# A decoder layer on eight cores: the eps of every norm moved into the variance aggregate as a third statistics triple

### What does this kernel compute?

```python
x = x + attn(_layernorm(x), ...)        # inside: 5 mixed inputs, w/k/v/r/g, wkv6 recurrence,
                                        # then a norm per head of 64 channels:
    yh = y.reshape(B, T, N, HEAD)
    mean = yh.mean(-1, keepdims=True)
    var = yh.var(-1, keepdims=True)
    yn = (yh - mean) / jnp.sqrt(var + 1e-05 * N)      # N = 2 heads
    return (yn.reshape(B, T, C) * gamma + beta) * g @ Wo.T
x = x + xattn(_layernorm(x), ctx, mask, ...)
x = x + ffn(_layernorm(x), router_w, bias, ...)       # top 4 of 16 experts, 2 shared ones
```

### What was edited?

The two statistics arrays get nine columns in place of six. At the start VectorE presets columns 6 to 8 of every row to the triple (0, 0, eps times the number of elements) by four memsets, and waits for them once, ahead of the first `bn_stats`. `bn_stats` writes columns 0 to 5 as before, and `bn_aggr` folds all nine, so that its variance contains eps. The `tensor_scalar` that added eps, its output (ve, gve) and its semaphore are gone: GpSimd waits for `bn_aggr` and reads the variance from mv or gmv, with a stride of two. Of those additions there were six for the layer norms and two for the head norm.

```diff
--- before.py
+++ after.py
@@ -126,9 +126,8 @@
         mask = sb("mask", [P, MK])
         wffn = sb("wffn", [P, EX, 3 * C])
 
-        stats = sb("stats", [P, NLN, 6])
+        stats = sb("stats", [P, NLN, 9])
         mv = sb("mv", [P, NLN, 2])
-        ve = sb("ve", [P, NLN])
         rstd = sb("rstd", [P, NLN])
         neghalf = sb("neghalf", [P, NLN])
         xn = sb("xn", [P, NLN, C])
@@ -160,9 +159,8 @@
         dsum = sb("dsum", [P, NK, NH])
         at = sb("at", [P, NK, NH, P])
         at2 = sb("at2", [P, NH, P])
-        gst = sb("gst", [P, NK * NH, 6])
+        gst = sb("gst", [P, NK * NH, 9])
         gmv = sb("gmv", [P, NK * NH, 2])
-        gve = sb("gve", [P, NK * NH])
         grs = sb("grs", [P, NK * NH])
         y = sb("y", [P, NK, C])
         z = sb("z", [C, S])
@@ -213,7 +211,7 @@
             sem(n) for n in ("d_xmix", "d_early", "d_proj", "d_gate", "d_ints", "d_post", "d_ctx", "d_out"))
         d_w = [sem(f"d_w{k}") for k in range(EX // WCH)]
         init_p, init_v, mask_done = sem("init_p"), sem("init_v"), sem("mask_done")
-        ln_st, ln_mv, ln_ve, ln_xn = sem("ln_st"), sem("ln_mv"), sem("ln_ve"), sem("ln_xn")
+        ln_st, ln_mv, ln_xn, eps_set = sem("ln_st"), sem("ln_mv"), sem("ln_xn"), sem("eps_set")
         ln_rstd = sem("ln_rstd")
         mix_pe, mixT_done, xx_done = sem("mix_pe"), sem("mixT_done"), sem("xx_done")
         own_pe, own_done, dx_done = sem("own_pe"), sem("own_done"), sem("dx_done")
@@ -230,7 +228,7 @@
         kq_up = [sem(f"kq_up{k}") for k in range(NK)]
         tot_up, at_dve, at_act = sem("tot_up"), sem("at_dve"), sem("at_act")
         lv_last, y_pe, y_done = sem("lv_last"), sem("y_pe"), sem("y_done")
-        gn_st, gn_mv, gn_ve, gn_rstd = sem("gn_st"), sem("gn_mv"), sem("gn_ve"), sem("gn_rstd")
+        gn_st, gn_mv, gn_rstd = sem("gn_st"), sem("gn_mv"), sem("gn_rstd")
         yT_pe, z_done, wo_pe, x1_done = sem("yT_pe"), sem("z_done"), sem("wo_pe"), sem("x1_done")
         wo_scaled, ob_pe, base_done, part_done = sem("wo_scaled"), sem("ob_pe"), sem("base_done"), sem("part_done")
         mq_pe, mq_done, kk_pe, kk_done = sem("mq_pe"), sem("mq_done"), sem("kk_pe"), sem("kk_done")
@@ -324,8 +322,8 @@
             def norm_rstd(n, first, tiles):
 
                 t = slice(first, first + tiles)
-                pool.wait_ge(ln_ve, n + 1)
-                g.tensor_tensor(rstd[:, t], ve[:, t], neghalf[:, t], ALU.pow).then_inc(ln_rstd, 1)
+                pool.wait_ge(ln_mv, first + tiles)
+                g.tensor_tensor(rstd[:, t], mv[:, t, 1], neghalf[:, t], ALU.pow).then_inc(ln_rstd, 1)
 
             pool.wait_ge(init_p, 3)
             norm_rstd(0, LN_MIX, 1)
@@ -361,8 +359,8 @@
 
             for k in range(NK):
                 t = slice(k * NH, (k + 1) * NH)
-                pool.wait_ge(gn_ve, k + 1)
-                g.tensor_tensor(grs[:, t], gve[:, t], neghalf[:, t], ALU.pow).then_inc(gn_rstd, 1)
+                pool.wait_ge(gn_mv, (k + 1) * NH)
+                g.tensor_tensor(grs[:, t], gmv[:, t, 1], neghalf[:, t], ALU.pow).then_inc(gn_rstd, 1)
             low(5, 8)
             norm_rstd(3, LN_X, NK)
             pool.wait_ge(pws_done, NK)
@@ -527,16 +525,11 @@
             v = nc.vector
 
             def row_stats(i, src):
-                v.bn_stats(stats[:, i, :], src).then_inc(ln_st, 1)
+                v.bn_stats(stats[:, i, 0:6], src).then_inc(ln_st, 1)
 
             def mean_variance(i):
                 dve.wait_ge(ln_st, i + 1)
                 v.bn_aggr(mv[:, i, :], stats[:, i, :]).then_inc(ln_mv, 1)
-
-            def with_eps(first, tiles):
-
-                dve.wait_ge(ln_mv, first + tiles)
-                v.tensor_scalar(ve[:, first:first + tiles], mv[:, first:first + tiles, 1], 1e-5, None, ALU.add).then_inc(ln_ve, 1)
 
             def moments(first, tiles, src):
 
@@ -544,7 +537,6 @@
                     row_stats(first + t, src(t))
                 for t in range(tiles):
                     mean_variance(first + t)
-                with_eps(first, tiles)
 
             def normed(n, first, tiles, src):
                 dve.wait_ge(ln_rstd, n + 1)
@@ -553,20 +545,23 @@
                                     ALU.subtract, ALU.mult).then_inc(ln_xn, 1)
 
             v.memset(junk[:], 0.0).then_inc(junk_done, 1)
+            v.memset(stats[:, :, 6:8], 0.0).then_inc(eps_set, 1)
+            v.memset(stats[:, :, 8:9], 1e-5 * C).then_inc(eps_set, 1)
+            v.memset(gst[:, :, 6:8], 0.0).then_inc(eps_set, 1)
+            v.memset(gst[:, :, 8:9], 1e-5 * NH * HD).then_inc(eps_set, 1)
             v.memset(rp[:], 0.0).then_inc(init_v, 1)
             v.memset(at[:], 0.0).then_inc(init_v, 1)
             own = lambda t: xnat[:, t, :]
             mix = lambda t: xmix[:, t, :]
             dve.wait_ge(d_xmix, 16)
+            dve.wait_ge(eps_set, 4)
 
             row_stats(LN_MIX, mix(0))
             row_stats(LN_MIX + 1, mix(1))
             mean_variance(LN_MIX)
             row_stats(LN_MIX + 2, mix(2))
-            with_eps(LN_MIX, 1)
             for t in range(1, MT):
                 mean_variance(LN_MIX + t)
-            with_eps(LN_MIX + 1, MT - 1)
             normed(0, LN_MIX, 1, mix)
             dve.wait_ge(d_early, 16)
             moments(LN_OWN, NK, own)
@@ -664,14 +659,11 @@
             def head_moments(k):
                 dve.wait_ge(y_done, k + 1)
                 for n in range(NH):
-                    v.bn_stats(gst[:, k * NH + n, :], y[:, k, head(n)]).then_inc(gn_st, 1)
+                    v.bn_stats(gst[:, k * NH + n, 0:6], y[:, k, head(n)]).then_inc(gn_st, 1)
                 for n in range(NH):
                     i = k * NH + n
                     dve.wait_ge(gn_st, i + 1)
                     v.bn_aggr(gmv[:, i, :], gst[:, i, :]).then_inc(gn_mv, 1)
-                t = slice(k * NH, (k + 1) * NH)
-                dve.wait_ge(gn_mv, (k + 1) * NH)
-                v.tensor_scalar(gve[:, t], gmv[:, t, 1], 1e-5 * NH, None, ALU.add).then_inc(gn_ve, 1)
 
             def gate(k):
                 dve.wait_ge(yT_pe, k + 1)
```

### What does the profiler show before the change?

The page is one execution under the profiler, slowest core; times in us unless marked ns, Lnnn a source line. Parts: engine busy times, 40 slices in busy tenths (PEclk is TensorE's granted clock), DMA queues, the critical chain, the costliest instruction groups (busy, mean ns, idle before and its releaser), DMA issues.

```text
span 63.6 us, 1306 instructions; the slowest of 8 cores (63.0 to 63.6 us)
## 1 busy us (share of the span) xinstructions
PE 58.6 (92%) x392; PEld 47.8 (75%) x393; DVE 46.0 (72%) x177; ACT 34.9 (55%) x106; POOL 26.5 (42%) x54
## 2 busy tenths in 40 slices
PE   4999799998969999999999997999999999999940
PEld 1333589785567978867579946999999999999930
DVE  4273993297999893899765565699999994958960
ACT  5200189998209999416996803199234948584200
POOL 6243400004936777389406660000000999986000
PEclk9999999999999999999999999999999999999999
DMA  0696499999999970000000000000000000000002
GB/s 0 177 196 238 113 191 205 267 250 296 298 313 325 368 302 20 0 0 0 5 0 0 0 0 10 0 0 0 0 0 0 0 0 15 0 0 0 0 0 82
DMA packets 2023, 5.84 MB, mean 92 GB/s; under 512 B 224, under 2 KB 608, under 8 KB 2016
## 3 DMA queue, kind: packets, MB, share of 16 engines
q1 hardware_dynamic: 2016, 5.76, 31.9%
HBM read 5.63 MB, written 0.13 MB: 91 GB/s over the span
## 4 chain that ended last, share of the span: by engine, by line
PE 79%; DMA 8%; DVE 6%; issue 2%; SPq 1%; ACT 0%; DVEq 0%
PE ps L1138 13%; DMA early<-in_early 8%; PE ps L970 6%; PE ps L1128 6%; PE ps L1127 6%; PE ps L1126 6%; PE ps L1095 5%; PE ps L901 3%; PE ps L1079 3%; PE ps L1087 3%; PE ps L1065 3%; PE ps L934 2%; PE ps L976 2%; PE ps L1053 1%; PE ps L1018 1%
## 5 line engine op out<-in xcount | busy, mean ns | idle before, releaser
L358 POOL TENSOR_TENSOR wl<-wffn,wh 128x256 fp32r<-128x256 f32 x15 | 10.6, 735 | 13.9 <-DVE r_tw L826 11.0
L1138 PE MATMUL ps<-wffn,aa 128*128 128x128 f32 x72 | 10.5, 276 | 0.0
L515 ACT ACTIVATE sg<-ps 128x256 f32<-128x256 f32 x16 | 5.9, 384 | 7.1 <-PE ps L1128 7.0
L1126 PE MATMUL ps<-xfh,wh 128*128 128x256 f32 x30 | 9.6, 319 | 0.0
L1138 PEld LDWEIGHTS ps<-wffn,aa 128*128 128x128 f32 x72 | 9.3, 192 | 0.2 <-DVE aa L847 0.2
L901 PE MATMUL ps<-junk 128*128 128x512 bf16 x21 | 7.8, 535 | 1.0 <-DVE junk L555 0.9
L1128 PE MATMUL ps<-xfh,wl 128*128 128x256 f32 x30 | 8.5, 285 | 0.0
L1127 PE MATMUL ps<-xfl,wh 128*128 128x256 f32 x30 | 8.5, 282 | 0.0
L847 DVE TENSOR_TENSOR aa<-sg,ps 128x256 f32<-128x256 f32 (+1 forms) x17 | 6.7, 398 | 1.3 <-PE ps L1138 0.7
L864 DVE SCALAR_TENSOR_TENSOR xtok<-ps,r_tw,xtok 128x128 f32<-128x128 f32 x20 | 6.0, 343 | 0.8 <-PE ps L1138 0.8
L901 PEld LDWEIGHTS ps<-junk 128*128 128x128 bf16 x22 | 2.7, 126 | 4.6 <-issue 3.0
(11 more groups left out here) (192 smaller groups left out, 124.3 us busy)
## 6 DMA issues: line engine op xcount, KB each, us to landing
wffn<-in_wffn SPq DMA_DIRECT2D x6, 576.0 KB, 11.5
early<-in_early SPq DMA_DIRECT2D x1, 408.0 KB, 5.0
proj<-in_proj SPq DMA_DIRECT2D x1, 384.0 KB, 5.5
post<-in_post SPq DMA_DIRECT2D x1, 352.0 KB, 5.8
gproj<-in_gproj SPq DMA_DIRECT2D x1, 280.0 KB, 4.0
ctxT<-in_ctxT SPq DMA_DIRECT2D x1, 256.0 KB, 6.0
xmix<-in_x_mix SPq DMA_DIRECT2D x1, 192.0 KB, 2.4
ints<-in_ints SPq DMA_DIRECT2D x1, 168.0 KB, 2.8
```

Of the source, the lines that this page charges most:

```text
L358: g.tensor_tensor(wl[:, e - WHOLE], wffn[:, e, 0:2 * C], wh[:, e - WHOLE].bitcast(F32), ALU.subtract).then_inc(wl_done, 1)
L515: a.activation(sg[:, e % DEPTH, :], gate, ACT.Silu).then_inc(sg_done, 1)
L1126: t.matmul(dst, hi, xfh[:], start=True, stop=False)
L1138: last = t.matmul(y_at(e, h), aa[:, e % DEPTH, tile(h)], wffn[:, e, 2 * C:3 * C], start=e <= E, stop=e != E)
```

### What were the times without the change?

| | before |
|---|---|
| median of 3 runs | 66.05 us (65.54 to 67.8) |
| the profiled execution's own time | 65.39 us |
| its span | 63.6 us (cores 63.0 to 63.6) |
| PE / DVE / ACT / POOL busy, share of the span | 92% / 72% / 55% / 42% |
| chain that ended last | PE 79%, DMA 8%, DVE 6%, issue 2% |

### What happened to the run time?

The kernel now needs 0.63% less time.

| | before | changed |
|---|---|---|
| median | 65.72 us | 65.31 us |
| ratio of the times, 95% interval | | 0.9937 [0.9919, 0.9955] |
| span of the profiled execution | 63.6 us | 63.3 us |
| chain that ended last | PE 79%, DMA 8%, DVE 6% | PE 85%, DVE 7%, POOL 1% |

The change makes the kernel 0.6% faster: 0.0063 x 65.72 = 0.41 us, with 0.30 to 0.53 us by the interval. The medians here are of 22 runs each, the 66.05 us of the table before of three. Five of the changed kernel's times (66.06 to 71.65 us) and one of the times before (67.8 us) are of disturbed runs, which stand in the medians and take no part in the ratio.

What follows compares the result with a forecast made beforehand. The prediction took TensorE, busy 92% of the span, to bound the kernel. It summed 0.2 + 0.1 + 0.03, less some for the aggregates, to about 0.3 us, giving 65.6 us, range 65.0 to 66.2.

Steps and rivals of the forecast that it cites:

- The start: First norms: without the 0.17 us addition, normalization and GpSimd's power begin about 0.2 us earlier ahead of dense TensorE work; gain 0.2 us.
- The head norm: Second addition, 0.17 us, delays gating product, base and residuals; TensorE's key matmul lets at most about 0.1 us through.
- The norm ahead of attention: Ahead of the attention: the power is finished before the row maximum it is multiplied with, so nothing is won.
- The last layer norm: Last norm: an earlier normalized tile finds the five junk matmuls still running, and gains at most 0.03 us.
- The aggregates: Aggregates on the path: the third triple lengthens each by a few elements, costing nothing to 0.1 us over all.
- The risk that the forecast named: Every norm on the path: dearer nine-value aggregate and strided read slowing GpSimd's power, 0.1 us each, ending at 66.4 us.

### Why was the prediction right in the sum, and wrong in two of its terms?

The forecast was 65.6 us, a gain of about 0.3 us and a time within 2%. The kernel took 65.31 us, 0.6% less than before, a gain of 0.41 us. That the sum came this near is in part luck: one of its terms was 0.1 us too large and another 0.17 us too small. The time was set between the 66.05 us that was the median of three runs and the 65.39 us of the profiled one; from the 65.72 us of 22 runs the same gain of 0.3 us would have given 65.4.

**The main cause.** TensorE is busy for 92% of the span, at full clock. At two places its next transpose waited for a normalized tile, at the start and in the last layer norm, and the additions of eps stood in VectorE's queue ahead of both normalizations. With the third triple used in the norms at the start alone, the length from the start of the own tiles' statistics to the last accumulation fell by 0.20 us (55.03 to 54.83, ratio 0.9969); in the last layer norm alone, by 0.19 us (to 54.84, ratio 0.9956). Together they give 0.39 of the 0.41 us that the whole change gives by the same measure (55.03 to 54.62); the head norm alone gave nothing.

**The start, forecast at 0.2 us: right.** The addition took 0.17 us just ahead of the normalization that TensorE awaited; with it gone the transpose began 0.22 us earlier behind the same statistics, and the dense chain behind it carried 0.20 us to the end. The three norms at the start were changed together, and no run separates them.

**The head norm, forecast at 0.1 us: nothing.** The step that failed was to take the 0.41 us for which the weight load of the next transpose stood idle, which the trace puts down to VectorE, as VectorE's to shorten. In the run that changed only the head norm, the gating product came 0.17 us earlier, the base 0.04 and the residual not at all: the residual followed the start of TensorE's output projection by 0.64 us in both kernels. The residual needs the projection's first products, and TensorE makes these in its own order; short gaps ahead of the base and the residual (0.08 and 0.11 us) took the gain up. That TensorE's order is what holds the residual is read from these rows; no run moved the projection. The ratio was 1.0008 [0.9985, 1.0032].

**The norm ahead of attention, forecast at nothing.** No run isolated it. But with the start's norms changed alone, and with all norms changed, the junk matmuls ahead of the last layer norm's transposes begin at the same 30.34 us after the start of the own tiles' statistics, so it gave nothing that can be seen. In the changed kernel, on its core 1, the power ends at 30.06 + 0.69 = 30.75 us and the product that needs it begins at 31.28, behind a row maximum of 0.69 us that began at 30.56.

**The last layer norm, forecast at 0.03 us: about 0.2 us.** This is the term that was mis-sized, and its reasoning was wrong. The forecast compared two ends, 37.97 us for the junk matmuls and 37.94 for the normalized tile, and concluded that an earlier tile would only find the junk still running. The step that failed is taking the end of the junk matmuls for what holds the transpose. The transpose begins with a weight load, which waits for the tile and not for the junk: it stood 0.05 us behind the tile in every kernel, and the transpose ended 0.38 to 0.39 us behind the tile, whether the junk matmuls ended 0.03 us after the tile (before) or 0.24 us after it (changed). Before, the load stood at 37.99 us, and the transpose held the chain for 0.34 us behind the junk; now it stands at 37.60, under the junk, and the transpose holds it for 0.16. The kernel before with one junk matmul more, whose 0.22 us should have been paid in full by the forecast's reasoning, took 1.64 us from the first junk matmul to the copy behind the transpose, as it did with five. So the whole of the tile's 0.21 us came through, and the junk matmuls covered none of it.

Those 0.21 us are more than the 0.15 us of the addition, because the addition had to wait until the second tile's aggregate had ended, and the normalization behind it waited too. From that aggregate's start to the normalization's it was 0.29 us before and 0.11 after; the normalization itself became 0.03 us shorter.

The Trainium skill says in "TensorE: Matmul & The Clock Gate", under "Architectural detail: the array is 16× 32×32, not 1× 128×128", that TensorE's queue can pull weight loads ahead of matmuls in flight, while VectorE's is strictly first in, first out. By the first rule a load whose tile is ready is done under the matmuls ahead of it; the trace agrees, with the load at 37.60 us and the junk ending at 37.78. By the second an instruction that nobody on the path needs still delays what stands behind it; the trace agrees here too: with the second tile's addition left in the queue the first tile's normalization began at 37.95 us, though the power that it needs had ended at 37.60, and no gain was made.

**The aggregates, forecast to cost nothing to 0.1 us over all: about that.** An aggregate of nine columns took 0.20 us where one of six took 0.18 in the last norm, and the pairs at the start 0.31 against 0.30. The risk that the forecast named, a dearer aggregate and a slower power on a strided variance by 0.1 us each, did not come about. The power took 558 ns for one column before and after, and for two columns 707 ns before and 695 after, with the stride.

### What carries over to other kernels?

Junk matmuls that end as the awaited tile arrives do not cover the step behind it. Here the transpose ended about 0.4 us after its tile whether the junk matmuls ended 0.03 or 0.25 us after the tile, so up to there the junk cost nothing and an earlier tile was worth all of its lead. So compare the filler's end with the end of the step that waits for the tile, and not with the tile's own. How far the junk could run before it does hold the transpose, no run here shows.

In an in-order queue, look at what stands between an operand's being ready and its use: an addition of 0.15 us for the next tile held this one, since it waited for its own operand first. Expect a second wait right behind the first: with only that addition gone the stretch to the copy fell from 1.64 to 1.52 us, because GpSimd's power then held the normalization, and to 1.44 us once the power's own addition was gone too. Where TensorE's own order sets a stage, as the rows of the head norm suggest, a faster VectorE is worth nothing there, whichever engine the trace names beside the idle time.

### What did the runs show of the hardware?

The third triple, of count zero and with eps times the number of elements as its third value, costs 0.01 to 0.02 us in each aggregate, against 0.14 to 0.17 us for an addition of its own. The runs give its time; the variance itself is in no trace. The four memsets of its constants cost 0.06 to 0.07 us each and lie in VectorE's wait for the first transfer.

GpSimd's power of 128 x 1 values takes 0.56 us and of 128 x 2 values 0.70 us; reading every second value did not slow it (695 ns against 707).

A transpose of 128 x 128 fp32 values ended 0.38 to 0.39 us after its tile on all eight cores of all eight kernels, with or without junk matmuls running when its weight load began.
